# GpSimd's second pair of row scatters held until the twelfth row load has landed

## The chip, the cores and the metric

The kernel runs on one core of a Trainium2 chip. The metric is the time of one execution on the device in microseconds (us), the median of several runs. Engine names in the rows: PE is TensorE (PEld its weight loads), DVE is VectorE, ACT is ScalarE, POOL is GpSimd, SP is SyncE, which here only issues DMAs.

## The reference

The input x is 2 x 1024 tokens of 256 numbers. A first layer adds a slot attention over a context of 154 tokens (three rounds); a second adds a mixture of experts, and only this second one matters here:

```python
x = x + _L0_xcond_ref(cond_1024, ctx_1024, _layernorm(x), ...)
h = _layernorm(x)                                  # 2048 tokens x 256
scores = sigmoid(h @ gate_w.T)                     # 32 experts in 8 groups
tki = top_k(masked(scores + gate_bias), 8)[1]      # 8 experts of each token
combine = one_hot(tki) * normalised scores * 2.5
routed = sum over e of combine[:, e] * (silu(h @ w_gate[e].T) * (h @ w_up[e].T)) @ w_down[e].T
x = x + routed + shared experts' part
```

## The kernel before, in words

All is written by hand in program order, one stream of instructions for each engine, with semaphores between them. The 2048 tokens are four blocks of 512 (NB = 4; block i has four groups of 128 tokens). Blocks 0 and 1 are the first pair, 2 and 3 the second, which runs later through the slot attention, the gate and the top-8 choice.

The mixture works on tiles of 128 rows. Each token's row (its 256 numbers, 32 weights and 32 destinations, 320 floats) is sent by GpSimd to the DRAM tensor xrows, once for each of its 8 experts, to the place that its expert has for it. That is `dispatch(i, step)` (line 601): two indirect DMAs of 128 rows (160 KB) each, the line of each being L609. A block takes 16 steps, so a pair takes 64 DMAs. The first pair's steps are written out between the small statistics that GpSimd computes for the attention (lines 658 to 698). Behind them stands a loop (lines 709 to 715) with the 32 steps of the second pair; from its 13th step on, one result scatter `scatter(n)` (lines 699 to 706, the DMA is L704) follows each step. The scatters that are left follow in a last loop (lines 716 and 717). There are 159 tiles (TILES), and GpSimd scatters the results of tiles 0 to 152; the last 6 (KEPT) are summed on TensorE instead (L2079).

SyncE loads the rows of tile n into one of twelve row buffers (ROWBUFS, L485), tile 0 once the first pair's scatters have all landed (L469), tile 33 once block 2's have, tile 63 once block 3's have (L476), and from tile 12 on only when the buffer's last tile has been turned and its own weights read (L483, L484). Loads 0 to 11 have no such wait and stand one behind the other; each raises a semaphore of its buffer, `row_in[n % 12]`, by 16 when it has landed. For each tile TensorE transposes the rows (`turn_row`, L1886), multiplies by gate and up weights (L2027), transposes the product (L2040) and multiplies by the down weights (L2047), for tiles n, n-1, n-2 and n-3 in one pass of its loop. ScalarE scales the result into a result buffer (L1477), which is `y_ready`. VectorE picks each row's weight and destination for three tiles at a time (L1246, L1255, L1264, L1266). GpSimd's `scatter(n)` waits for that result and destination and sends 128 rows (128 KB) to the DRAM tensor yrows. A result buffer is written again only when its last scatter has landed (48 buffers at first, then 41; from tile 130 on 21 of them).

The output needs, for each of 16 groups of 128 tokens, the 8 results of each token. SyncE loads them back (`ask_back(g)`, L456 and for the last group L452, 1 MB each) into three buffers in turn, in its own program between the row loads: group 0 right behind the load of tile 128, group 2 right behind that of tile 133, and so on. Group 0 waits until the scatters of tiles 0 to 95 have landed, group 2 for those to 103, group 8 for those to 127, group 12 for all 153 (L435). VectorE adds the eight (L1304, L1307, L1310) and adds them to x (L1313); group 0 in its pass 120, group 2 in pass 126. Groups 12 to 15 come behind the last tile. Then VectorE adds TensorE's sums of the last six tiles (L1333), and the output is stored.

The waits that matter for the order, as they stand in SyncE's program:

```python
if g == 0:
    wait_scattered(-(-OF_FIRST // YGROUP) * YGROUP)   # OF_FIRST 95
if g == 2:
    wait_scattered(-(-(YFIRST + YBUFS + TOPK) // YGROUP) * YGROUP)
if g == T:                                            # T 8
    wait_scattered(-(-OF_THREE // YGROUP) * YGROUP)   # OF_THREE 127
if g == EARLY_SUMS:                                   # 12
    wait_scattered(TILES - KEPT)
```

Of the kernel before, what the change touches and what calls it, by code (L numbers as in the profile page):

```python
# [57 lines left out]
ROWBUFS = 12  # L58
# [38 lines left out]
def build(nc, x, ctx_in, rows_in, bias_in, cols_in, mats_in, gate_wT, experts, out, xrows, yrows):  # L97
    with ExitStack() as stack:
# [3 lines left out]
        def sem(name):  # L102
            return stack.enter_context(nc.semaphore(name))
# [208 lines left out]
        row_in = [sem(f"row_in{i}") for i in range(ROWBUFS)]  # L312
# [198 lines left out]
        def gpsimd_program():  # L511
            gp = nc.gpsimd
# [193 lines left out]
                    in_=ybuf[y_place(n)], in_offset=None).then_inc(scattered[n // YGROUP % YGROUPS], 16)  # L706


            n = 0
            for k in range(2 * Q * TOPK):  # L710
                i, step = Q + k // (2 * TOPK), k % (2 * TOPK)
# [1370 lines left out]

        sync_program()
        gpsimd_program()
        vector_program()
        scalar_program()
# [37 lines left out]
```

## Time and profile before

| | |
|---|---|
| three runs | 613.55, 615.45, 616.21 us; median 615.45 us |
| span of the profiled execution | 615.6 us (no other time stands with it; it lies inside the three runs) |
| PE busy | 563.7 us (92%) |
| PEld busy | 419.9 us (68%) |
| DVE busy | 411.4 us (67%) |
| ACT busy | 372.2 us (60%) |
| POOL busy | 363.9 us (59%) |
| DMA | 119.69 MB, 194 GB/s over the span |

The times in rows count from the span's start. "Busy" is the share in which an instruction of the engine was running; the time that an engine's queue needs between two DMAs that it issues is counted as idle.

### The profile page before, as it was taken

How to read it: one execution, taken by the hardware profiler on the slowest of the kernel's cores; microseconds unless marked ns; L12 is line 12 of the kernel's file. 1: busy time of each engine (PE TensorE's matmuls, PEld its weight loads, DVE VectorE, ACT ScalarE, POOL GpSimd, SP SyncE). 2: the span in 40 equal slices, each digit the busy share in tenths (PEclk: the TensorE clock that was granted, in tenths of full speed). 3: DMA queues.
4: the chain of work that ended last, by engine and by line, in shares of the span. 5: the costliest groups of instructions: out<-in, count | busy, mean ns of one | idle time of the engine just before them, and what ended most of it. 6: DMA issues, size and time to landing. Idle time of an engine off the chain costs nothing.

```text
span 615.6 us, 11543 instructions
## 1 busy us (share of the span) xinstructions
PE 563.7 (92%) x2669; PEld 419.9 (68%) x2669; DVE 411.4 (67%) x1587; ACT 372.2 (60%) x993; POOL 363.9 (59%) x414
## 2 busy tenths in 40 slices
PE   3989989889998898698998999999999999999995
PEld 2656557655766455455656888888888888888774
DVE  6965675986768987648776444445444444698778
ACT  1858888768776755552611666566566666676660
POOL 4334233622143377886777777777777777777730
PEclk9979999999999799899799999999999999999998
DMA  7999300000000023239364999876666667999956
GB/s 259 394 397 380 120 0 2 0 1 0 2 0 1 14 94 118 97 118 341 119 223 179 314 315 338 284 224 205 202 207 201 210 199 216 353 412 397 413 184 244
DMA packets 62063, 119.69 MB, mean 194 GB/s; under 512 B 8667, under 2 KB 45583, under 8 KB 59951
## 3 DMA queue, kind: packets, MB, share of 16 engines
q1 hardware_dynamic: 48079, 77.63, 37.5%
q0 software_dynamic: 13488, 41.04, 17.7%
q8 instruction: 25, 0.41, 0.3%
q10 hardware_dynamic: 432, 0.29, 0.2%
q14 instruction: 39, 0.32, 0.2%
HBM read 61.29 MB, written 57.64 MB: 193 GB/s over the span
## 4 chain that ended last, share of the span: by engine, by line
PE 70%; DVE 10%; POOL 6%; ACT 6%; DMA 5%; issue 3%; SPq 0%; DVEq 0%; POOLq 0%; ACTq 0%
PE ps L2027 20%; PE ps L2047 10%; PE ps L1689 6%; PE ps L1663 6%; PE ps L1678 5%; PE ps L1886 5%; PE ps L1702 5%; POOL xrows L609 4%; DMA hat<-yrows 3%; PE ps L2040 3%; PE ps L1649 2%; PE ps L1781 2%; PE ps L1787 2%; DVE tokrow L749 2%; DMA xs<-in_x 1%
## 5 line engine op out<-in xcount | busy, mean ns | idle before, releaser
L2027 PE MATMUL ps<-arena,mats 128*128 x636 | 164.2, 381 | 0.3 <-issue 0.3
L609 POOL DMA_INDIRECT xrows<-tokrow,place_of x128 | 125.8, 983 | 42.9 <-issue 37.2
L1274 DVE TENSOR_TENSOR mats<-ps,mats 128x128 f32<-128x128 f32 x159 | 46.3, 291 | 104.1 <-ACT mats L1460 99.8
L2027 PEld LDWEIGHTS ps<-arena,mats 128*128 128x128 f32 x636 | 108.5, 190 | 9.3 <-issue 0.8
L2047 PE MATMUL ps<-arena,mats 128*128 x318 | 95.7, 383 | 1.0 <-DVE mats L1281 1.0
L1460 ACT ACTIVATE mats<-ps 128x128 f32<-128x128 f32 x159 | 44.1, 277 | 57.0 <-PE ps L2027 57.0
L1453 ACT COPY mats<-ps 128x256 f32<-128x256 f32 x159 | 57.9, 364 | 11.8 <-PE ps L1886 11.8
L1402 ACT ACTIVATE hat<-tokrow,shift,rstd 128x256 f32<-128x256 f32 x96 | 49.7, 590 | 14.1 <-POOL shift L540 14.1
L1394 ACT ACTIVATE hat<-tokrow,total 128x256 f32<-128x256 f32 x96 | 47.5, 499 | 17.0 <-DVE tokrow L814 10.3
L2047 PEld LDWEIGHTS ps<-arena,mats 128*128 128x128 f32 x318 | 48.0, 191 | 13.5 <-issue 1.9
L545 POOL TENSOR_SCALAR var_eps<-variance 128x4 f32<-128x4 f32 x24 | 6.4, 266 | 83.5 <-ACT hat L1394 83.2
L704 POOL DMA_INDIRECT yrows<-hatT,mats x48 | 46.4, 967 | 14.6 <-issue 10.4
L1689 PE MATMUL ps<-hatT,arena 128*128 128x512 f32 x96 | 48.6, 654 | 4.4 <-ACT hatT L1409 4.4
L1702 PE MATMUL ps<-mats,hat 128*128 128x256 f32 x192 | 44.4, 384 | 4.5 <-ACT hat L1429 4.5
L1663 PE MATMUL ps<-hatT,arena 128*128 128x512 f32 x96 | 44.8, 615 | 2.1 <-ACT hatT L1409 2.1
L2040 PE MATMUL ps<-ident,mats 128*128 128x128 f32 x159 | 43.6, 274 | 2.7 <-DVE mats L1274 2.5
L704 POOL DMA_INDIRECT yrows<-tokrow,mats x38 | 38.5, 1013 | 11.6 <-issue 9.4
L1702 PEld LDWEIGHTS ps<-mats,hat 128*128 128x128 f32 x192 | 35.6, 190 | 13.7 <-ACT hat L1429 4.8
L1678 PE MATMUL ps<-arena 128*128 128x257 f32 x192 | 44.3, 384 | 0.1
L1678 PEld LDWEIGHTS ps<-arena 128*128 128x128 f32 x192 | 36.1, 192 | 6.8 <-DVE arena L803 1.2
L1689 PEld LDWEIGHTS ps<-hatT,arena 128*128 128x128 f32 x96 | 19.8, 211 | 27.1 <-issue 21.2
L536 POOL TENSOR_TENSOR rstd<-var_eps,minus_half 128x4 f32<-128x4 f32 x16 | 18.6, 1165 | 29.1 <-DVE var_eps L739 29.0
(239 smaller groups left out, 1136.4 us busy)
## 6 DMA issues: line engine op xcount, KB each, us to landing
hat<-xrows SPq DMA_DIRECT2D x81, 160.0 KB
rows<-xrows SPq DMA_DIRECT2D x78, 160.0 KB
arena<-in_experts SPq DMA_DIRECT2D x4, 1920.0 KB, 18.9
xrows<-padrow SPq DMA_DIRECT2D x32, 160.0 KB
hat<-yrows SPq DMA_DIRECT2D x5, 1024.0 KB, 9.0
tokrow<-yrows SPq DMA_DIRECT2D x5, 1024.0 KB, 9.6
hatT<-yrows SPq DMA_DIRECT2D x5, 1024.0 KB, 9.3
xrows<-padrow SPq DMA_DIRECT2D x1, 4960.0 KB
```

The source lines that it names most:

```text
L609: gp.indirect_dma_start(out=xrows[:, :], out_offset=bass.IndirectOffsetOnAxis(ap=place_of[:, g, k:k + 1], axis=0), in_=tokrow[:, g, :], in ...
L704: gp.indirect_dma_start(out=yrows[:, :], out_offset=bass.IndirectOffsetOnAxis(ap=scatter_to[:, n:n + 1], axis=0), in_=ybuf[y_place(n)], in ...
L1394: it = ac.activation(hat[:, g, :], slots[:, g, :], ACT.Square, bias=total[:, g:g + 1], scale=-float(D), accum_out=variance[:, g:g + 1])
L1402: ac.activation(into[:, g, :], source[:, g, :], ACT.Identity, bias=shift[:, g:g + 1], scale=rstd[:, g:g + 1]).then_inc(normed[i // Q], 1)
L1453: ac.copy(turned_row[u], bank(4 + u)[:, 0:D]).then_inc(row_copied, 1)
L1663: mm = te.matmul(bank(banks_of(i)[h]), kq[:, dc, j * NH:j * NH + P], hatT[b][:, dc, span_of(i)], start=dc == 0, stop=dc == DC - 1)
L1678: mm = te.matmul(bank(banks_of(i)[k])[:, 0:D + 1], attn[b][:, h, t * P:(t + 1) * P], vscaled[b][:, h, 0:D + 1], start=h == 0, stop=h == 1)
L1689: mm = te.matmul(bank(banks_of(i)[fc]), w1g[:, dc, fc * P:(fc + 1) * P], hatT[b][:, dc, span_of(i)], start=dc == 0, stop=dc == DC - 1)
L1702: mm = te.matmul(bank(banks_of(i)[k])[:, t * D:(t + 1) * D], gel[i][:, fc, s:s + P], mat("w2", fc), start=fc == 0, stop=fc == DC - 1)
L2027: mm = te.matmul(bank(6 + u)[:, 0:2 * I], turned_row[u][:, dc * P:(dc + 1) * P], arena[:, dc * D:(E - 1) * WCOL + (dc + 1) * D][:, bass.ds ...
L2040: te.transpose(bank(u)[:, 0:I], act[u], ident[:, :]).then_inc(act_turned, 1)
L2047: te.matmul(bank(2 + u)[:, 0:D], actT[u], arena[:, 2 * D:(E - 1) * WCOL + 3 * D][:, bass.ds(at, D)], start=True, stop=True).then_inc(down_ ...
```

## The change

One wait is added in GpSimd's program, ahead of the loop of the second pair's scatters: it goes on only when the load of tile 11 (the twelfth) has landed. Nothing else is changed; all lines behind it have one number more.

```diff
@@ -706,6 +706,7 @@
                     in_=ybuf[y_place(n)], in_offset=None).then_inc(scattered[n // YGROUP % YGROUPS], 16)
 
 
+            gp.wait_ge(row_in[ROWBUFS - 1], 16)
             n = 0
             for k in range(2 * Q * TOPK):
                 i, step = Q + k // (2 * TOPK), k % (2 * TOPK)
```

The order of the instructions stays the same on each engine. In the built program the wait is one more condition of the first L609 of the second pair, beside those on its tokens, their places and their weights.

## Rows read from the trace of the kernel before

**Rows 1.** The profile's first part: busy time, share of the span, instructions.
```profile
PE 563.7 (92%) x2669; PEld 419.9 (68%) x2669; DVE 411.4 (67%) x1587; ACT 372.2 (60%) x993; POOL 363.9 (59%) x414
```

**Rows 2.** Chain of work that ended last, its end: start, us, what.
```profile
589.27 0.96 POOL yrows L704
...
590.54 4.44 DMA yrows<-tokrow,mats
595.03 4.97 DMA hat<-yrows
600.03 1.30 DVE hat L1304 x2
...
611.97 1.29 DVE xs L1333 x2
```

**Rows 3.** Timeline of POOL: start, us, what [idle before it, put down to].
```profile
310.67 0.96 POOL L609 DMA_INDIRECT xrows<-tokrow,place_of  x1 [0.30 <-issue]
311.94 0.96 POOL L609 DMA_INDIRECT xrows<-tokrow,place_of  x1 [0.30 <-issue]
...
416.03 0.96 POOL L609 DMA_INDIRECT xrows<-tokrow,place_of  x1 [0.30 <-issue]
...
513.88 0.96 POOL L704 DMA_INDIRECT yrows<-hatT,mats  x1 [0.31 <-issue]
...
555.90 1.46 POOL L704 DMA_INDIRECT yrows<-block_sum,mats  x1 [0.30 <-issue]
...
590.54 0.96 POOL L704 DMA_INDIRECT yrows<-tokrow,mats  x1 [0.31 <-issue]
```

**Rows 4.** Line L704: idle time of POOL before it (us, times), its largest part.
```profile
  issue: 34.1, 112
```

**Rows 5.** Timeline of SP's queue: start, us from first to last, what, how many.
```profile
314.18 3.65 SPq L485 DMA_DIRECT2D hat<-xrows  x6
318.01 3.56 SPq L485 DMA_DIRECT2D rows<-xrows  x6
...
523.43 0.33 SPq L456 DMA_DIRECT2D hat<-yrows  x1
...
531.49 0.33 SPq L456 DMA_DIRECT2D hatT<-yrows  x1
...
563.23 0.33 SPq L456 DMA_DIRECT2D hatT<-yrows  x1
```

**Rows 6.** Stretches of 1 us: busy of PE, PEld, DVE, ACT, POOL; PEclk, DMA share, GB/s.
```profile
324.00:325.00 1.00, 1.00 (x13) 1.00 (x12) 0.14 (x2) 0.00 (x0) 0.70 (x2) 1.00 0.95 374
325.00:326.00 1.00, 1.00 (x15) 1.00 (x14) 0.00 (x0) 0.00 (x0) 0.69 (x2) 1.00 0.43 169
```

**Rows 7.** Line L609, all 128: from start to landing.
```profile
DMA to landing us min/median/max: 2.5/2.5/7.4
```

**Rows 8.** Line L485 between 418 and 419 us: durations in ns, first and last start.
```profile
L485 SPq DMA_DIRECT2D hat<-xrows x1: 333/333/333, 418.7 to 418.7; - x1
```

**Rows 9.** Timeline of PE: start, us, what.
```profile
329.64 0.42 PE L1886 MATMUL ps<-ident,hat 128*128 128x128 f32 x2
...
435.14 0.38 PE L1886 MATMUL ps<-ident,hat 128*128 128x128 f32 x2
...
588.80 0.60 PE L2047 MATMUL ps<-arena,mats 128*128 x2
...
605.20 3.62 PE L2079 MATMUL ps<-shared,tokrow 128*128 128x256 f32 x16
```

**Rows 10.** Timeline of ACT.
```profile
589.43 0.47 ACT L1477 ACTIVATE tokrow<-ps,mats 128x256 f32<-128x256 f32 x1
```

**Rows 11.** Timeline of DVE.
```profile
437.33 0.36 DVE L1255 TENSOR_TENSOR mats<-hat,mats 128x192 f32<-128x192 f32 x1
...
530.73 1.28 DVE L1304 TENSOR_TENSOR hat<-hat 128x512 f32<-128x512 f32 x2
...
555.84 1.29 DVE L1304 TENSOR_TENSOR hatT<-hatT 128x512 f32<-128x512 f32 x2 [0.62 <-DMA hatT<-yrows]
```

## The prediction

> **What bounds the kernel now.** I read the busy shares first. TensorE leads with 92% and GpSimd stands at 59% [rows 1], which would make a pause on GpSimd look free. The share misleads, so I read the end of the chain next: TensorE is not what the last 25 us hang on. The chain runs through GpSimd's last two result scatters, then 4.44 us until the last one has landed, then 4.97 us for the first load back, then VectorE's sums of four groups from 600.03 to 611.97 [rows 2]. Third, GpSimd's timeline. From the first scatter of the second pair, at 311.94, to the last result scatter, at 590.54 [rows 3], stand 64 + 153 = 217 indirect DMAs, each of 0.96 us or more with 0.30 us ahead of it. Up to tile 95's scatter, the 160th of them, the pace is (513.88 - 311.94) / 159 = 1.270 us [rows 3], which is just 0.96 + 0.30. So GpSimd never waits there: the gaps are put down to "issue" in 112 of 153 cases [rows 4], and the others have the same 0.30 us. Its queue is a packed chain of 278.6 us that starts right behind the first pair's last scatter (310.67).
>
> Is it the chain to its very end? The result of tile 152 is multiplied at 588.80 [rows 9] and scaled from 589.43 to 589.90 [rows 10]; its scatter starts at 590.54 [rows 3], 0.6 us later. TensorE and GpSimd come out almost together, with GpSimd last. That 0.6 us is all the distance that TensorE would have to lose or gain to change the order, but GpSimd has no slack in either case.
>
> **The change part by part.**
>
> *The wait itself.* Loads 6 to 11 start at 318.01 and fill 3.56 us [rows 5]; the last of them is 0.33 us long, so it starts at 321.24. Its landing isn't shown. From below: a 160 KB scatter takes 2.5 us from start to landing [rows 7], which is 323.7. From above: with the scatters running beside the loads the DMA share stays at 0.95 until 325.0 and falls to 0.43 right after [rows 6], so the loads were through by 325.0. In the changed kernel no scatter runs beside them, and they are issued one in 0.64 us, 256 KB a us, below the 374 GB/s that row shows to be possible. So I take the lower end, 323.7, and 0.2 us for GpSimd to go on: 323.9. The pause is 323.9 - 311.94 = **12.0 us**, between 11.6 (GpSimd going on at once, and the landing 0.2 us quicker) and 13.2 (the upper end).
>
> *What is queued behind it.* Everything on GpSimd: 64 row scatters and 153 result scatters. With no slack in the queue [rows 3, 4], the last one starts 12.0 us later, at 602.5.
>
> *Who waits for them, in order.* (1) Block 2's scatters gate the load of tile 33. I cost this at nothing: the loads run twelve tiles ahead of TensorE, whose passes from tile 63's turn (435.14) to tile 152's last product, 92 passes on (588.80), take 1.67 us each [rows 9], so they are 20 us ahead, and 12 fit in that. (2) Block 3's last scatter starts at 416.03 [rows 3] and releases the load of tile 63 at 418.7 [rows 8]; that becomes 430.7, tile 65 about 1.5 us later, landed by 434.7 to 435.7. TensorE turns tile 63 at 435.14, where it would have landed at 433.2 [rows 9], and VectorE picks for tiles 63 to 65 at 437.33 [rows 11]. So the prefetch that covers it shrinks from 14 us to about 2, and nothing stalls, or 1 to 2 us do. (3) Result buffers: the tightest reuse is tile 133's, which needs the scatters up to 119; at 1.27 to 1.35 us each behind 513.88 that is about 545.5, with the pause and the landing 560, while TensorE, by (4), is then past 561. Nothing. (4) The loads back. Group 0 needs tile 95's scatter: 513.88 + 12.0 + 2.5 = 528.4, where it was asked for at 523.43 [rows 3, 5], 5.0 us late. VectorE's first sum stood at 530.73 [rows 11], so the load had at most 7.3 us; it now comes 5 us late, VectorE waits, and TensorE behind it. Group 2 needs tile 103's, eight slots later: 524.0 + 14.5 = 538.5 against 531.49 [rows 5], 7.0 late. Group 8 needs tile 127's: 555.90 + 12.0 + 1.46 + 1.5 = 570.9 against 563.23 [rows 3, 5], 7.7 late. These are not added up, since each later place has already moved with TensorE: in all TensorE is pushed back by about 8 us.
>
> *At the end.* TensorE's result of tile 152 is ready at 589.9 + 8 = 598, GpSimd comes to it at 602.5, so GpSimd alone sets the end, and the 8 us of TensorE are covered by its 12.0. TensorE's sums of the last six tiles ended at 608.8 [rows 9]; they would end near 617, before VectorE asks for them at 611.97 + 12.0 = 624.0 [rows 2]. Landing, load back, four sums and store are as long as before.
>
> *What could shorten it.* From 513.88 to 590.54 stand 57 scatters; at 1.270 they would take 72.4 us, they took 76.7, so 4.3 us are stretched instructions. If their cause were the load on the DMA engines, it might go when the scatters fall behind the loads back: 4.3 us off. The longest, 1.46 us at 555.90 [rows 3], runs beside a VectorE addition of two tiles in SBUF that started at 555.84 [rows 11], and I therefore keep the stretch in the sum: all twelve early sums still lie beside the scatters. The Trainium skill (SBUF — State Buffer, Who interferes with whom) has a rule for this: a VectorE instruction with two SBUF inputs contends with a GpSimd instruction that reads SBUF, and whichever comes second blocks. By that rule the stretch stays, as the row suggests, and the sum is 627.6; by the other reading it is 623.3. Also the last scatter took 4.44 us to land [rows 2] where 2.5 is usual [rows 7]; up to 1.9 us could go.
>
> *Sum.* 615.6 + 12.0 = 627.6 us for the profiled execution. The median of the runs is 0.2 us below its span, so **627.5 us**, 2.0% slower.
>
> **The rivals.**
>
> *A. The stretch goes.* The pause is right, but GpSimd catches up some of it where its instructions were stretched, and the last landing is the usual one: 627.5 - 4.3 - 1.9 = 621.3 at the most, 624 if half. For it: the late scatters see fewer row loads beside them. Against: the row at 555.90.
>
> *B. No change.* GpSimd has hidden slack: the 0.30 us gaps hide waits for results, and it catches up before 590.54, or the wait passes at once since the loads have landed. Against: the pace of 1.270 us over 159 scatters, and loads that aren't even issued at 311.94. Then 615.5.
>
> *C. Faster.* The loads of tiles 0 to 11 land sooner without the scatters beside them, tile 0 is turned sooner, and TensorE, 92% busy, sets the end. The scatters share the engines with the loads until 325.0 [rows 6], and a row load that lands 1.3 us sooner could be worth as much if TensorE waited for it: 614.2. It decides only if TensorE waits for rows at 329.64 [rows 9]; load 0 was issued 15 us earlier, at 314.18 [rows 5], and GpSimd would have to have slack as well. The Trainium skill (DMA: Bandwidth & Descriptors, Issuing engines are not separate DMA queues) has SP's and GpSimd's transfers run on the same 16 engines, which is what such a wait would be for; the share that halves at 325.0 [rows 6] agrees.
>
> *D. TensorE overtakes GpSimd.* The late loads back push TensorE by more than GpSimd's pause. GpSimd then waits for results again, and the loss is TensorE's. It decides from 12.0 + 0.6 = 12.6 us. With 8 us in the sum, it takes 2 us at tile 63 and some 3 more at groups 0, 2 and 8 whose loads, asked for in a burst with delayed row loads, take longer than the 7.3 us above: 13 to 16 us, so 629 to 632.
>
> **How the numbers follow.** Forecast (10.5 to 14 us slower): 0.74. A: 0.12. D: 0.08. B: 0.04. C: 0.02. A measurement of this kernel can tell about 0.5%, 3.1 us. The range leaves out B, C and the upper half of D, and takes in the bounds of the pause (+1.2, -0.4), most of A and the spread of the runs (1.9 us below the median, 0.8 above): 622 to 631. Slower by over 0.5% are the forecast, A and D: 0.94; within 0.5% is B: 0.04; faster 0.02.
>
> **What would show it.** In the changed profile: the first L609 of the second pair starts near 323.9, with an idle of 12 us before it that ends with a row load; from there the pace is 1.27 us again; the load of tile 63 near 430.7; the loads back of groups 0 and 2 near 528 and 538; a VectorE idle of about 5 us ahead of its first L1304 (now L1305), put down to the DMA from yrows; the last scatter near 602.5 and the last sum near 624. It is wrong if the pause is closed anywhere before 602, if GpSimd shows gaps over 0.30 us ahead of L705, or if the first row tiles reach TensorE sooner than 329.64 and the end moves with them.

## The result and the profile after

The changed kernel takes 627.6 us in the median of four runs, the kernel before 615.2 us on the same chip: 1.020 times as long, with a 95% interval from 1.0174 to 1.0225. That is 12.4 us more, against 12.0 forecast, and 627.6 against 627.5. One correction belongs to that agreement. The profiled execution of the changed kernel took 627.66 us by the clock outside and 626.4 us from first to last instruction, so about 1.3 us lie around a span. I had set the span of before, 615.6 us, equal to its execution. With 1.3 us added it was an execution of 616.9, slower than all runs shown, and span against span the difference is 10.8 us. In the trace of the changed kernel everything ahead of the second pair stands 1.04 us earlier (309.63 against 310.67 in [rows 3]), which is chance between executions. Corrected for it the end has moved by 11.8 us.

The busy shares of the changed kernel, the page's first part, answer to [rows 1] and hardly differ:

```profile
PE 568.4 (91%) x2669; PEld 422.6 (67%) x2669; DVE 412.0 (66%) x1587; ACT 372.7 (59%) x993; POOL 363.7 (58%) x414
```

GpSimd's timeline in the changed kernel, from the first pair's last scatter, and its last three result scatters (start, us, what, idle before it and what ended that); it answers to [rows 3]:

```profile
309.63 0.96 POOL L609 DMA_INDIRECT xrows<-tokrow,place_of  x1 [0.30 <-issue]
322.74 0.96 POOL L609 DMA_INDIRECT xrows<-tokrow,place_of  x1 [12.15 <-DMA rows<-xrows]
324.01 0.96 POOL L609 DMA_INDIRECT xrows<-tokrow,place_of  x1 [0.31 <-issue]
...
598.20 1.15 POOL L704 DMA_INDIRECT yrows<-expls,mats  x1 [0.37 <-ACT expls L1478]
599.82 1.00 POOL L704 DMA_INDIRECT yrows<-tokrow,mats  x1 [0.47 <-ACT tokrow L1478]
601.45 1.32 POOL L704 DMA_INDIRECT yrows<-tokrow,mats  x1 [0.63 <-ACT tokrow L1478]
```

The one long idle is the new wait. The two starts are 13.11 us apart where they were 1.27, a pause of **11.84 us**. From 322.74 to 601.45 the 217 DMAs take 278.7 us, where they took 278.6 before: nothing was made good. New is what stands at the last three, idle of 0.37 to 0.63 us that ends with ScalarE's scaled result. TensorE has fallen back so far that GpSimd waits for it again, by 0.07 + 0.17 + 0.33 = 0.6 us beyond the usual 0.30. Gaps over 0.30 us ahead of the result scatters were one of the prediction's signs of being wrong. It calls their line L705, but they stand ahead of the added wait and keep L704. What they mean is taken up under the push of TensorE below.

The loads in SyncE's queue, answering to [rows 5], and the DMA stretches beside [rows 6]:

```profile
312.96 3.29 SPq L485 DMA_DIRECT2D hat<-xrows  x6
316.43 3.24 SPq L485 DMA_DIRECT2D rows<-xrows  x6
...
527.21 0.33 SPq L456 DMA_DIRECT2D hat<-yrows  x1
...
539.70 0.33 SPq L456 DMA_DIRECT2D hatT<-yrows  x1
...
573.75 0.33 SPq L456 DMA_DIRECT2D hatT<-yrows  x1
```

```profile
321.00:322.00 1.00, 1.00 (x4) 0.24 (x2) 0.00 (x0) 0.00 (x0) 0.00 (x0) 1.00 0.70 238
322.00:323.00 1.00, 1.00 (x10) 0.96 (x9) 0.87 (x4) 0.00 (x0) 0.26 (x1) 1.00 0.02 5
```

The last row load starts at about 319.3 (316.43 + 3.24 - 0.33), the DMA engines fall silent at 322, and GpSimd goes on at 322.74, 3.4 us behind that start. The three loads back are 3.8, 8.2 and 10.5 us later than before, or 4.8, 9.3 and 11.6 with the 1.04 us.

The end of the chain of work that ended last, answering to [rows 2]:

```profile
600.23 0.45 PE ps L2048 x2
600.68 0.02 issue
600.70 0.48 ACT tokrow L1478
601.18 0.27 issue
601.45 4.45 DMA yrows<-tokrow,mats
605.95 4.82 DMA hat<-yrows
610.80 1.30 DVE hat L1305 x2
...
622.74 1.29 DVE xs L1334 x2
```

The landing is 4.45 us again (4.44 before), the load back 4.82 (4.97), the sums up to the last two as long as before. Only their place has changed. The chain now passes from TensorE's last product through ScalarE to the last scatter; before it hung on GpSimd alone.

The last stretches show where TensorE lost its time (columns as in [rows 6]). The rows of VectorE (DVE) are its largest two waits for a load back, those of TensorE (PE) the gaps behind them and tile 152's last product:

```profile
530.00:534.00 4.00, 2.34 (x13) 1.66 (x11) 1.35 (x3) 1.85 (x7) 3.08 (x4) 1.00 1.02 410
534.00:538.00 4.00, 3.70 (x14) 2.87 (x15) 3.44 (x11) 1.59 (x6) 3.09 (x4) 0.70 1.02 393
538.00:542.00 4.00, 4.00 (x21) 3.37 (x20) 2.35 (x7) 2.51 (x9) 3.37 (x3) 0.87 0.68 184
...
586.00:590.00 4.00, 1.05 (x7) 0.60 (x5) 1.74 (x4) 0.97 (x3) 2.89 (x4) 1.00 1.04 419
590.00:594.00 4.00, 4.00 (x13) 3.09 (x14) 2.38 (x8) 1.54 (x5) 2.97 (x4) 0.57 1.01 418
```

```profile
532.62 1.29 DVE L1305 TENSOR_TENSOR hat<-hat 128x512 f32<-128x512 f32 x2 [2.69 <-DMA hat<-yrows]
...
588.23 1.35 DVE L1305 TENSOR_TENSOR hat<-hat 128x512 f32<-128x512 f32 x2 [3.71 <-DMA hat<-yrows]
```

```profile
534.30 0.33 PE L2041 MATMUL ps<-ident,mats 128*128 128x128 f32 x1 [1.96 <-DVE mats L1275]
...
589.96 0.33 PE L2041 MATMUL ps<-ident,mats 128*128 128x128 f32 x1 [2.95 <-DVE mats L1275]
...
600.07 0.60 PE L2048 MATMUL ps<-arena,mats 128*128 x2
```

TensorE is busy 2.34 of 4 us and then 1.05 of 4 us while VectorE waits, and right behind each of these stretches its granted clock is down, 0.70 and 0.57 of the full 2.4 GHz; a value between is a mean of the two levels. In the kernel before every stretch of 4 us from 510 to 602 has 1.00.

### The profile page after: what moved, and what is told of

Same layout as the page of the kernel before. It is cut to its first block, busy times and chain, and to the rows that moved or that the text cites. A ratio compares the mean times of both kernels' runs of the same rounds, so it can differ in the third digit from the quotient of the medians.

```text
span 626.4 us, 11544 instructions
## 1 busy us (share of the span) xinstructions
PE 568.4 (91%) x2669; PEld 422.6 (67%) x2669; DVE 412.0 (66%) x1587; ACT 372.7 (59%) x993; POOL 363.7 (58%) x414
## 4 chain that ended last, share of the span: by engine, by line
PE 67%; DVE 10%; DMA 7%; POOL 6%; ACT 6%; issue 3%; SPq 1%; DVEq 0%; POOLq 0%; ACTq 0%
PE ps L2028 18%; PE ps L2048 9%; PE ps L1690 6%; PE ps L1664 6%; PE ps L1679 5%; PE ps L1703 5%; PE ps L1887 5%; DMA hat<-yrows 4%; POOL xrows L609 3%; PE ps L2041 2%; PE ps L1650 2%; PE ps L1782 2%; PE ps L1788 2%; DVE tokrow L750 2%; DMA xs<-in_x 1%
## 5 line engine op out<-in xcount | busy, mean ns | idle before, releaser
L2028 PE MATMUL ps<-arena,mats 128*128 x636 | 166.1, 384 | 0.9 <-ACT mats L1454 0.9
L609 POOL DMA_INDIRECT xrows<-tokrow,place_of x128 | 126.1, 985 | 54.9 <-issue 36.9
L2028 PEld LDWEIGHTS ps<-arena,mats 128*128 128x128 f32 x636 | 109.6, 192 | 10.6 <-issue 1.8
L2048 PE MATMUL ps<-arena,mats 128*128 x318 | 97.0, 387 | 1.0 <-DVE mats L1282 1.0
L1454 ACT COPY mats<-ps 128x256 f32<-128x256 f32 x159 | 58.0, 365 | 11.7 <-PE ps L1887 11.7
L1403 ACT ACTIVATE hat<-tokrow,shift,rstd 128x256 f32<-128x256 f32 x96 | 49.7, 590 | 14.1 <-POOL shift L540 14.1
L1395 ACT ACTIVATE hat<-tokrow,total 128x256 f32<-128x256 f32 x96 | 47.5, 499 | 17.4 <-DVE tokrow L815 10.5
L2048 PEld LDWEIGHTS ps<-arena,mats 128*128 128x128 f32 x318 | 48.6, 193 | 13.8 <-issue 2.3
L704 POOL DMA_INDIRECT yrows<-hatT,mats x48 | 46.8, 975 | 14.6 <-issue 11.3
L1690 PE MATMUL ps<-hatT,arena 128*128 128x512 f32 x96 | 48.8, 656 | 4.4 <-ACT hatT L1410 4.4
L704 POOL DMA_INDIRECT yrows<-tokrow,mats x38 | 38.6, 1015 | 12.1 <-issue 8.2
L1664 PE MATMUL ps<-hatT,arena 128*128 128x512 f32 x96 | 43.1, 595 | 2.1 <-ACT hatT L1410 2.1
L1650 PE MATMUL ps<-ident,hat 128*128 128x128 f32 x192 | 28.6, 286 | 7.9 <-ACT hat L1403 5.5
```

What stands on the lines that cost most here:

```text
L609: gp.indirect_dma_start(out=xrows[:, :], out_offset=bass.IndirectOffsetOnAxis(ap=place_of[:, g, k:k + 1], axis=0), in_=tokrow[:, g, :], in ...
L704: gp.indirect_dma_start(out=yrows[:, :], out_offset=bass.IndirectOffsetOnAxis(ap=scatter_to[:, n:n + 1], axis=0), in_=ybuf[y_place(n)], in ...
L1395: it = ac.activation(hat[:, g, :], slots[:, g, :], ACT.Square, bias=total[:, g:g + 1], scale=-float(D), accum_out=variance[:, g:g + 1])
L1403: ac.activation(into[:, g, :], source[:, g, :], ACT.Identity, bias=shift[:, g:g + 1], scale=rstd[:, g:g + 1]).then_inc(normed[i // Q], 1)
L1454: ac.copy(turned_row[u], bank(4 + u)[:, 0:D]).then_inc(row_copied, 1)
L1664: mm = te.matmul(bank(banks_of(i)[h]), kq[:, dc, j * NH:j * NH + P], hatT[b][:, dc, span_of(i)], start=dc == 0, stop=dc == DC - 1)
```

## The experiments

Two theories stood against each other. **Packed queue**: GpSimd has no slack from 311.94 to its last scatter, so a pause anywhere in it costs its own length. **TensorE behind late loads**: the loss comes in because rows or results come late to TensorE and VectorE. A third possibility is that it matters to keep loads and scatters apart. The kernels ran in three groups (1 to 4, 5 to 8, 9 to 11), each beside its own runs of the kernel before (medians 614.75, 612.47 and 615.19 us); all costs are worked out from the ratio to those.

**1. A shorter wait.**

```diff
-            gp.wait_ge(row_in[ROWBUFS - 1], 16)
+            gp.wait_ge(row_in[0], 16)
```

> GpSimd waits for the first row load instead of the twelfth. Load 0 is issued 2.2 us after the second pair's first scatter stood in the trace of before (314.18 against 311.94), lands 2.5 us later, GpSimd goes on at about 316.9: a pause of 4.9 us. Packed GpSimd (my theory): every microsecond of pause is a microsecond at the end, so 4.9 us over before, 620. If it is TensorE's late loads back that cost (group 0 asked late): little or nothing, since a shift of 4.9 us uses up the slack that the loads back had; 615 to 618. If what costs is that loads and scatters are kept apart: the full 12 us cannot come back, as this kernel keeps only the first load apart; 0 to 2 us.

Ratio 1.0071 (1.0033 to 1.0108), which is 4.4 us. The timeline of GpSimd in this kernel:

```profile
308.84 0.96 POOL L609 DMA_INDIRECT xrows<-tokrow,place_of  x1 [0.30 <-issue]
314.69 0.96 POOL L609 DMA_INDIRECT xrows<-tokrow,place_of  x1 [4.89 <-DMA hat<-xrows]
```

The pause is 5.85 - 1.27 = 4.58 us. The cost is its length.

**2. The same wait where it waits for nothing.**

```diff
             for k in range(2 * Q * TOPK):
                 i, step = Q + k // (2 * TOPK), k % (2 * TOPK)
+                if k == 10:
+                    gp.wait_ge(row_in[ROWBUFS - 1], 16)
                 dispatch(i, step)
```

> The same wait for the twelfth load, but ahead of the second pair's eleventh step, behind 20 of its scatters. GpSimd comes there near 337, the load landed by 325, so nothing is waited for. Packed GpSimd: no change, 615.2 within 1 us. A cost of the wait by itself (an extra semaphore on a GpSimd DMA) would show as more than 1 us.

Ratio 0.9987 (0.995 to 1.0025): no difference. In its timeline all gaps around that step are 0.30 us. The wait as such is free.

**3 and 4. A pause without a wait, at the same place and behind the row scatters.** Both edits are of the kernel before; `idle` is a new tensor of 48 columns, its first four set to 1.

```diff
+            for j in range(11):
+                gp.tensor_tensor(idle[:, 4 + 4 * j:8 + 4 * j], idle[:, 0:4], minus_half[:, 0:4], ALU.pow)
             n = 0
```

> No wait on a load; instead GpSimd computes 11 small powers (1.04 to 1.2 us each in the trace of before, so 11.5 to 13 us) at the place where the changed kernel waits. Packed GpSimd: as slow as the changed kernel, 11.5 to 13 us over before, 626.7 to 628.2, whatever the rows do. If it is the bond to the load's landing that costs: no more than 2 us.

The fourth kernel has the same two lines ahead of the last loop, `for n in range(n, TILES - KEPT)`.

> The same 11 powers, but behind the loop of the second pair: the 64 row scatters and the result scatters 0 to 19 go out on time, so no row load is later than before; only the result scatters from 20 on are late. Packed GpSimd: the same 11.5 to 13 us over before, 626.7 to 628.2. If the loss comes in through the row loads (tile 33 or 63 late) it is gone: 615 to 617.

GpSimd's timeline in the fourth:

```profile
414.27 0.96 POOL L706 DMA_INDIRECT yrows<-tokrow,mats  x1 [0.30 <-issue]
415.26 10.81 POOL L719 TENSOR_TENSOR idle<-idle,minus_half 128x4 f32<-128x4 f32 x11
426.26 1.16 POOL L706 DMA_INDIRECT yrows<-tokrow,mats  x1 [0.19 <-issue]
```

The pause was 10.7 us in both (the powers follow each other faster than I had allowed for). The ratios are 1.0170 (1.0096 to 1.0243) and 1.0179 (1.0108 to 1.0250), 10.5 and 11.0 us. So neither the bond to a load nor the row scatters being late is the cause: in the fourth kernel they go out on time and the loss is whole.

**5 and 6. GpSimd relieved of 8 result scatters,** in the kernel before and in the changed one.

```diff
-            sy.dma_start(yrows[TOPK * EARLY_SUMS * P:TOPK * B * S, :].rearrange("(p n) d -> p n d", p=P),
+            sy.dma_start(yrows[0:TOPK * B * S, :].rearrange("(p n) d -> p n d", p=P),
...
             for n in range(n, TILES - KEPT):
-                scatter(n)
+                if n // YGROUP != 4:
+                    scatter(n)
```

These are the scatters of tiles 32 to 39, whose part is then missing from the output. The waits on them are counted down to match, and the write of zeros at the start, early in the attention, now covers all of yrows' results.

> The kernel before, relieved of the result scatters of tiles 32 to 39 (their rows of yrows keep the zeros that are written at the start, so these tiles' part is missing from the output). GpSimd has 8 x 1.27 = 10.1 us less to do. In the trace of before it came to the last result 0.6 us after it was ready, so TensorE sets the end at once: the gain is 0.6 us and what earlier loads back save TensorE (its gaps there are 1.6 us in all), 613 to 614.5. If GpSimd alone set the end with TensorE far ahead, the gain would be the full 10 us: 605.

> The changed kernel, relieved of the same 8 scatters. Packed GpSimd: the pause of 11.8 us is made good up to 1.7 us, so 10 us of the 12 come back: 615.5 to 618. If the loss is carried by the late start of the row scatters or by late row loads (tile 33, tile 63), the relief, which comes behind both, gives nothing back: 625 to 628.

Before: ratio 1.0001 (0.9976 to 1.0025), so 10 us less work gain nothing that shows beyond the interval of 1.5 us. Changed: 1.0023 (0.9995 to 1.0051), 1.4 us over before, so some 11 of the 12 us are back. The last two result scatters in the relieved kernel before, then in the relieved changed one:

```profile
587.04 1.01 POOL L704 DMA_INDIRECT yrows<-tokrow,mats  x1 [0.47 <-ACT tokrow L1479]
588.67 1.32 POOL L704 DMA_INDIRECT yrows<-tokrow,mats  x1 [0.62 <-ACT tokrow L1479]
```

```profile
591.43 0.97 POOL L704 DMA_INDIRECT yrows<-tokrow,mats  x1 [0.30 <-issue]
592.70 0.96 POOL L704 DMA_INDIRECT yrows<-tokrow,mats  x1 [0.31 <-issue]
```

In the first GpSimd has caught up and waits for ScalarE's results; in the second it has not quite. So in the kernel before two engines reach the end together: slack for GpSimd is worth at most the 1.5 us of that interval, and lack of it costs at once.

**7. The same pause late,** ahead of the scatter of tile 131, when groups 0 to 7 have been asked for and the scatters for group 8 are out.

```diff
             for n in range(n, TILES - KEPT):
+                if n == 131:
+                    for j in range(11):
+                        gp.tensor_tensor(idle[:, 4 + 4 * j:8 + 4 * j], idle[:, 0:4], minus_half[:, 0:4], ALU.pow)
                 scatter(n)
```

> The 11 powers (10.7 us in the two kernels that have run) ahead of the scatter of tile 131, where the loads back of groups 0 to 11 have all been released. Packed GpSimd: 10.7 us over before, 625.5, with TensorE's gaps as short as before (1.6 us). If late loads back and TensorE behind them carry the loss: 615 to 617.

Ratio 1.0180 (1.0152 to 1.0208), 11.0 us. Here the powers run beside VectorE's early sums, take 11.77 us instead of 10.81, and the pause is 571.74 - 558.80 - 1.27 = 11.67 us:

```profile
558.80 0.96 POOL L706 DMA_INDIRECT yrows<-tokrow,mats  x1 [0.30 <-issue]
559.79 11.77 POOL L721 TENSOR_TENSOR idle<-idle,minus_half 128x4 f32<-128x4 f32 x11
571.74 1.04 POOL L706 DMA_INDIRECT yrows<-tokrow,mats  x1 [0.19 <-issue]
```

VectorE's early sums waited 0.4 us in all in this kernel, against 12.5 us in the changed one, and TensorE's longest gap was 1.26 us. Counted from the first pair's last scatter, tile 152's last product comes after 278.7 us (586.01 - 307.34), where it takes 278.1 us before (588.80 - 310.67) and 290.4 us in the changed kernel (600.07 - 309.63). The full loss is there without the push through late loads back.

**8. A double pause:** the changed kernel with the 11 powers behind its wait.

> The wait for the twelfth load and the 11 powers behind it: a pause of 11.8 + 10.7 = 22.5 us. Packed GpSimd: 22.5 us over before, 637.5. If TensorE's stalls come on top (row load of tile 63 now near 441, 6 us behind its turn): up to 641.

Ratio 1.0396 (1.0359 to 1.0433), 24.3 us (22.0 to 26.5), for a pause of 331.73 - 307.65 - 1.27 = 22.8 us. Tile 63's load now comes far too late, in TensorE's timeline and in two stretches behind it:

```profile
440.70 0.69 PE L1891 MATMUL ps<-ident,hat 128*128 128x128 f32 x2 [7.33 <-DMA hat<-xrows]
```

```profile
438.00:442.00 4.00, 1.30 (x4) 1.16 (x5) 0.00 (x0) 0.37 (x1) 2.88 (x3) 0.50 0.58 161
442.00:446.00 4.00, 4.00 (x17) 2.94 (x15) 2.08 (x9) 1.29 (x4) 3.02 (x4) 0.74 0.99 342
```

TensorE stands for 7.33 us, comes back at half clock (1.2 GHz), and the total still follows the pause: GpSimd works on through that stop (2.88 of 4 us busy) on results that lie ready.

**9 and 10. TensorE held instead,** by 74 transposes of the identity ahead of tile 70, in the kernel before and in the changed one. They took 8.2 us (445.2 to 453.4) in the first.

```diff
             for n in range(TILES + 3):
+                if n == 70:
+                    for _ in range(74):
+                        te.transpose(bank(4)[:, D:D + P], ident[:, :], ident[:, :])
                 if 1 <= n < TILES:
```

> The kernel before, with 74 more transposes of the identity on TensorE ahead of tile 70 (0.11 us apart, as the two of a tile stand, 8.1 us). If TensorE and GpSimd are two equal limits (my theory since the kernel with 8 fewer scatters gained nothing): TensorE's 8 us cost nearly all, less GpSimd's 0.6 us and the up to 1.6 us of waits for loads back that a later TensorE doesn't have: 6 to 8 us over before. If GpSimd alone set the end: 0 to 1.

> The changed kernel with the same 74 transposes. In its trace the late loads back push TensorE by 12 us; a TensorE that is already 8 us late waits for them by 8 us less. So the two don't add: 0 to 1.5 us over the changed kernel in this call. If the push by the loads back were work that TensorE lost for good: 8 us over it.

> The changed kernel itself, beside the others on the same chip: 11.8 to 12.5 us over before.

Before: ratio 1.0080 (1.0049 to 1.0111), 4.9 us (3.0 to 6.8), less than the 6 to 8 expected, though the interval holds the lower part of that. In its trace the last two scatters wait 0.47 and 0.62 us for results, so TensorE has caught GpSimd up. Tile 152's last product comes 285.0 us behind the first pair's last scatter (593.82 - 308.81), 6.9 us later than before: its stops behind the transposes have shrunk from 1.9 to 0.7 us, which is where the rest of the 8.2 us went. The end of this execution hangs on something that the prediction does not weigh:

```profile
603.50 0.32 SPq L452 DMA_DIRECT2D arena<-yrows  x1
```

```profile
DVE arena L1304 <- DMA arena<-yrows: 0.2, 1, 0.2
```

The load back of the last group waits not only for the scatters but for TensorE's very last product. It stood at 598.48 before, where VectorE did not wait for it. Here its 8.92 us end the chain, and VectorE waits 0.2 us for it. In the changed kernel with the transposes VectorE waits 0.9 us for the same load.

Changed: 627.9 us against 626.5 for the changed kernel in this group (1.0189, 1.0137 to 1.0237, and 1.0171, 1.0126 to 1.0215, over before): 1.4 us, which the intervals don't tell from nothing. 8 us more work on TensorE are nearly free in the changed kernel: tile 152's last product comes 290.8 us behind the first pair's last scatter (599.12 - 308.31), 0.4 us later than without them. In the repeated run of the changed kernel the pause was 321.63 - 308.83 - 1.27 = 11.5 us.

**11. A try at something faster:** GpSimd, free behind its last scatter, adds group 14 in the kernel before.

```diff
+            gp.wait_ge(back_in[g % 3], 16 * (g // 3 + 1))
+            for k in (0, 2):
+                after(gp.tensor_tensor(y[:, k:k + 2, :], y[:, k:k + 2, :], y[:, k + 4:k + 6, :], ALU.add))
...
-            for g in range(EARLY_SUMS, EARLY_SUMS + TQ):
+            for g in (EARLY_SUMS, EARLY_SUMS + 1, EARLY_SUMS + 3):
```

> The kernel before, in which GpSimd, idle behind its last scatter, adds group 14's eight results and VectorE only those of groups 12, 13 and 15. VectorE's last stretch is 4 x 2.98 us in the trace of before; one of them less is 2.9 us off, 0.5%, if GpSimd is done by 609 (group 14 loaded by about 603, and its five additions 5 us by the 2.4 us that 128x1024 took it in L568). If VectorE and GpSimd slow each other, or the load of group 15 comes last: 0 to 1.5 us off.

Ratio 1.0003 (0.9978 to 1.0027): nothing. Rows of VectorE and of GpSimd from that kernel:

```profile
605.26 0.43 DVE L1324 TENSOR_TENSOR hat<-hat 128x256 f32<-128x256 f32 x1
...
608.24 1.52 DVE L1324 TENSOR_TENSOR tokrow<-tokrow 128x256 f32<-128x256 f32 x1
609.80 1.37 DVE L1327 TENSOR_TENSOR xs<-xs,tokrow 128x256 f32<-128x256 f32 x1
611.96 2.01 DVE L1318 TENSOR_TENSOR arena<-arena 128x512 f32<-128x512 f32 x2 [0.79 <-DMA arena<-yrows]
```

```profile
608.22 2.67 POOL L728 TENSOR_TENSOR hatT<-hatT 128x512 f32<-128x512 f32 x2 [13.13 <-DMA hatT<-yrows]
```

The same addition takes VectorE 0.43 us alone and 1.52 us beside GpSimd's. The Trainium skill (SBUF — State Buffer, Who interferes with whom) has a VectorE instruction with two SBUF inputs and a GpSimd instruction that reads SBUF contend for one read interface; these rows agree. But in this execution, at 621.04 us the slowest of its twelve, they are not what keeps the gain away. The load of the last group, issued at 602.07, takes 9.8 us to land, and VectorE waits 0.79 us for it, so additions at their usual length would only have made that wait longer. The expectation named both causes; the trace puts the load last. How it stands in the faster executions is not shown.

All pauses of GpSimd together, in the order of their length:

| Kernel | pause, us | over before, us (95%) |
|---|---|---|
| wait behind 20 scatters | 0 | -0.8 (-3.1 to 1.5) |
| wait for the first load | 4.6 | 4.4 (2.0 to 6.6) |
| powers, same place | 10.7 | 10.5 (5.9 to 14.9) |
| powers, behind the row scatters | 10.7 | 11.0 (6.6 to 15.4) |
| powers, late | 11.7 | 11.0 (9.3 to 12.7) |
| the change | 11.8 | 12.3 (10.7 to 13.8) |
| wait and powers | 22.8 | 24.3 (22.0 to 26.5) |

The slope is 1, whatever makes the pause and wherever it stands.

## Why the prediction was right, and where it was not

*What bounds the kernel:* right. GpSimd's queue, 59% busy on the page, is full once the 0.30 us ahead of each DMA are counted, and the seven rows of the table show it. That it and TensorE "come out almost together" was right too, and stronger than I made of it: 10 us less on GpSimd gain nothing that shows, 8 us more on TensorE cost about 5.

*The pause:* 12.0 us forecast, 11.84 measured. GpSimd went on 3.4 us behind the last load's start where I had 2.7, but the loads were issued a little faster, 0.58 us apart instead of 0.64.

*Tile 63:* "nothing stalls, or 1 to 2 us do". Its load stood at 430.3, with SyncE's wait as forecast, and the same VectorE wait as before (0.49 us of TensorE) was all. The double pause shows what the 2 us of cover were worth.

*TensorE pushed back by about 8 us:* this step failed. In TensorE's timeline the last product of tile 152 moved from 588.80 to 600.07, 11.3 us, or 12.3 with the 1.04 us. Two terms were too small or missing. The first is the landing of a scatter beside the loads back. The third load back was to be 7.7 us late and was 11.6: I had given the scatter that releases it 3 us, and SyncE issued the load 5.9 us behind the start of tile 127's scatter, with the DMA share near 1:

```profile
567.85 0.96 POOL L704 DMA_INDIRECT yrows<-block_sum,mats  x1 [0.31 <-issue]
```

The rows of before already said so. There the load stood 7.3 us behind the same scatter (555.90 to 563.23 in [rows 3] and [rows 5]), and SyncE's last wait ahead of it was for the scatters:

```profile
SPq L435 <- DMA yrows<-tokrow,mats: 0.7, 1, 0.7
```

VectorE's waits for loads back grew from 4.2 to 12.5 us in the twelve early sums (the first of them, forecast at about 5 us, was 2.69). The second term is the clock. An undisturbed pass of TensorE takes 1.63 us. From tile 108 to tile 152 the passes take 14.1 us more than that, and 1.9 us more in the kernel before. The three passes inside the stretches with 0.70, 0.87 and 0.57 hold 3.4 us of it, which is what the stretches themselves give: (0.30 + 0.13 + 0.43) x 4 = 3.4. The stops hold the other 8.7 us of the growth, and 8.7 and 3.4 are 12.1 of the 12.3 us. The Trainium skill (TensorE: Matmul & The Clock Gate, HAM oscillation — how this bites in real kernels) says that a matmul kernel which waits for DMAs is throttled again behind each wait. The trace agrees behind the two longest stops, 1.96 and 2.95 us, and not behind the others of 0.36 to 1.18 us, where the clock stayed at 1.00; in the changed kernel with the transposes it stayed there behind a stop of 2.24 us too. I had left the clock out.

It did not spoil the number, since TensorE's loss lies beside GpSimd's. But it used up the cover: 12.3 us against the point of 12.6 at which rival D begins (12.4 with the pause as measured), and the 0.6 us that the last three scatters wait are its first sign. So part of the good agreement is luck: with the pause as it was and a push only a little longer, rival D would have set the end. That TensorE's push does not add is shown from two sides, by the late pause (all of the loss, hardly any push) and by the 74 transposes in the changed kernel (8 us more work, hardly any loss).

*The stretch stays:* right. The 57 scatters behind tile 95's took 76.7 us before. In the changed kernel the whole queue takes 0.1 us more than before, with at most 0.6 us of waiting in it, so no 4.3 us were won, and rival A falls. The last landing stayed too, at 4.45 us. The trace of before shows what the stretch goes with. Between 526 and 586 us, with the DMA share near 1 throughout, 24 scatters start while an addition of an early sum runs on VectorE, and 17 of them take over 1.0 us, up to 1.46. Of the 20 others none takes over 0.97 us. In the changed kernel it is 11 of 21 against 1 of 27 between 530 and 594 us. The stretch goes with VectorE's additions, then, and not with the DMA share. The eleventh experiment shows the other direction, VectorE's additions stretched beside GpSimd's.

*B and C:* the wait did wait, for 11.84 us, and TensorE turned tile 0 at the same place in its order, without waiting for a row, at 328.61 (329.64 before, which is the 1.04 us). Before, all twelve loads had landed by 325.0, 4.6 us ahead of the turn of the first tile at 329.64; in the changed kernel that lead is 6 us. Keeping loads and scatters apart bought a longer lead and nothing else.

## What to carry to other kernels

An engine that issues DMAs is judged by the pace of its queue, instruction plus gap, and not by its busy share: here 59% busy was a full queue, and each microsecond of pause in it was one at the end. Before a queue is made to wait so that another's transfers run free, ask whether anyone waits for those transfers; all twelve loads were in 4.6 us before the first was used. Where two engines reach the end together, relief of one is worth next to nothing and a delay of either is paid, here in full for GpSimd and with about 5 of 8 us for TensorE.

## What the runs showed that I had not expected

A scatter by GpSimd lands in 2.5 us in the median, but beside the 1 MB loads back at a DMA share near 1 the load that waits for it was issued 5.9 us behind its start in the changed kernel and 7.3 us in the kernel before. Of the scatters that start while an addition of an early sum runs, 17 of 24 are stretched in the kernel before; of the others at the same DMA share none of 20. Two stops of TensorE, of 1.96 and 2.95 us, were followed by 8 and 4 us with a clock between 0.57 and 0.87, and another of 2.24 us in the changed kernel with the transposes was not, so the length of a stop alone does not tell. A 128x256 addition of VectorE takes 1.52 us instead of 0.43 when GpSimd adds beside it. And behind the two paths that I had weighed stands a third, from TensorE's last product through the load of the last group, which was the last to end in the traces of both kernels with more work for TensorE and of the one with GpSimd's sums.
